# Edge counting, input normalization and node projection as one stage of a graph layer, with the edge keys written as step functions

## The diff under test

Groups are of 5 tiles and windows of 24 destinations. A key is no longer one-hot: ScalarE writes the sign of (column - key + 0.5) over 241 columns, TensorE sums that, and VectorE takes half the difference of neighbouring columns while it adds a group's sum to CT. GpSimd writes the source one-hots of three groups of four and VectorE those of the fourth in one instruction. Twelve groups are counted before and among the transposes of the normalized x, and two groups beside each of the first 26 of the 40 projection units. The rows of zeros are written at the start of attention.

```diff
-GROUP = 10
+GROUP = 5
-WIN = 48
+WIN = 24
 KEYS = NT * WIN
...
+    SLOTS = 4
+    BANKS = 4
...
-            sp.wait_ge(zeros_ready, 1)
-            sp.dma_start(s.slot_rows.rearrange("(i p) d -> p i d", p=P),
-                         zeros[:, :].unsqueeze(1).to_broadcast([P, SLOT_TILES, 2 * D])).then_inc(slots_zeroed, 16)
-            sp.wait_ge(slots_zeroed, 16)
...
+    def by_dve(self, g):
+        return g % 4 == 3
+    def pool_sources(self, pool, g):
+        if g >= self.SLOTS:
+            pool.wait_ge(self.group_used, g - self.SLOTS + 1)
+        for j in range(GROUP):
+            pool.tensor_scalar(self.src_slots(g)[:, j, :], self.iota[0:TILE_E, 0:P], self.table[0:TILE_E, g, 1, j:j + 1],
+                               None, ALU.is_equal).then_inc(self.src_onehots, 1)
+    def dve_sources(self, dve, g):
+        if g >= self.SLOTS:
+            dve.wait_ge(self.group_used, g - self.SLOTS + 1)
+        dve.tensor_tensor(self.src_slots(g), self.iota[0:TILE_E, 0:P].unsqueeze(1).to_broadcast([TILE_E, GROUP, P]),
+                          self.table[0:TILE_E, g, 1, :].unsqueeze(2).to_broadcast([TILE_E, GROUP, P]), ALU.is_equal
+                          ).then_inc(self.dve_onehots, 1)
+    def act_keys(self, act, g):
+        if g == 0:
+            act.wait_ge(self.keys_made, 1)
+        if g >= self.SLOTS:
+            act.wait_ge(self.group_used, g - self.SLOTS + 1)
+        for j in range(GROUP):
+            act.activation(self.key_slot(g * GROUP + j), self.iota[0:TILE_E, :], ACT.Sign,
+                           bias=self.table[0:TILE_E, g, 0, j:j + 1]).then_inc(self.key_steps, 1)
+    def dve_piece(self, dve, g):
+        ...
+        column = dve.value_load(self.window_i[0:1, g:g + 1, 0], min_val=0, max_val=N - 1)
+        dve.wait_ge(self.group_used, g + 1)
+        if g >= 1:
+            dve.wait_ge(self.added, g)
+        bank = self.sum_bank(g)
+        windows = lambda ap: ap.rearrange("p (c w) -> p c w", w=WIN)
+        upper = windows(self.upper[:, g % 2, :])
+        piece = self.s.CT[:, :, bass.ds(column, WIN)]
+        dve.scalar_tensor_tensor(out=upper, in0=windows(bank[:, 1:KEYS + 1]), scalar=0.5, in1=piece, op0=ALU.mult,
+                                 op1=ALU.add).then_inc(self.differed, 1)
+        dve.wait_ge(self.differed, g + 1)
+        dve.scalar_tensor_tensor(out=piece, in0=windows(bank[:, 0:KEYS]), scalar=-0.5, in1=upper, op0=ALU.mult,
+                                 op1=ALU.add).then_inc(self.added, 1)
+        if g + 3 < GROUPS_E and self.by_dve(g + 3):
+            self.dve_sources(dve, g + 3)
+    def pe_group(self, pe, g):
+        if g >= self.BANKS:
+            pe.wait_ge(self.added, g - self.BANKS + 1)
+        ...
+        for j in range(GROUP):
+            pe.wait_ge(self.key_steps, g * GROUP + j + 1)
+            ...
+            ins = pe.matmul(self.sum_bank(g)[:, 0:KEYS + 1], self.src_slots(g)[:, j, :], self.key_slot(g * GROUP + j),
+                            start=(j == 0), stop=(j == GROUP - 1))
+        ins.then_inc(self.group_used, 1)
...
+def count_and_project(nc, s, x_dram, xt, weights, att_src, att_dst, h_hi, h_lo, attention):
+    FIRST_GROUPS = 12
+    GROUPS_A_UNIT = 2
+    COUNT_UNITS = (GROUPS_E - FIRST_GROUPS) // GROUPS_A_UNIT
...
+        @block.scalar
+            for g in range(4):
+                count.act_keys(act, g)
+            act.wait_ge(variance_ready, 1)
+            act.activation(deviation[:, :], variance[:, :], ACT.Sqrt).then_inc(deviation_ready, 1)
+            split(0)
+            for g in range(4, 7):
+                count.act_keys(act, g)
+            for n in range(len(turns)):
+                high(n)
+                if n % 3 == 2 and 7 + n // 3 < FIRST_GROUPS:
+                    count.act_keys(act, 7 + n // 3)
+            for g in groups_of(0):
+                count.act_keys(act, g)
+            for n in range(heads * NT):
+                j, t = divmod(n, NT)
+                for g in groups_of(n + 1):
+                    count.act_keys(act, g)
+                act.wait_ge(summed, n + 1)
+                ...
+                act.activation(h_hi[:, t, j * cols:(j + 1) * cols], s.ps[n % 4][:, 0:cols], ACT.Copy,
+                               scale=1 / WSCALE).then_inc(hi_ready, 1)
...
+        @block.vector
+            for n in range(heads * NT):
+                j, t = divmod(n, NT)
+                for g in groups_of(n):
+                    count.dve_piece(dve, g)
+                if n == COUNT_UNITS:
+                    count.dve_end(dve)
+                ...
+                dve.wait_ge(hi_ready, n + 1)
+                (two products with the attention vectors and h_lo, as before)
...
+        @block.tensor
+            for n in range(heads * NT):
+                j, t = divmod(n, NT)
+                for g in groups_of(n):
+                    count.pe_group(pe, g)
+                ...
+                (18 matmuls of the unit, as before)
...
 (attention)
         @block.sync
         def _(sp):
+            sp.wait_ge(zeroed, 2)
+            for half in range(2):
+                sp.dma_start(s.slot_rows[:, half * D:(half + 1) * D].rearrange("(i p) d -> p i d", p=P),
+                             stack[:, 0:DC, :].rearrange("p c n -> p (c n)").unsqueeze(1)
+                             .to_broadcast([P, SLOT_TILES, D])).then_inc(slots_zeroed, 16)
             for n in range(3 * PAIRS):
                 i, m = divmod(n, 3)
                 if n < 2:
                     continue
                 sp.wait_ge(w_lo_ready, n - 1)
                 load_qkv(sp, w32, w_qkv, i, m, w_loaded[n % 2])
...
                 if n == LAST_MAX:
+                    dve.wait_ge(slots_zeroed, 32)
```

More of the change, by code:

```diff
@@ L325, in count_edges @@
[L325 to L336, removed]
@@ L369, in _ @@
[L369 to L382, removed]
@@ new lines, in __init__ @@
+        self.s = s
+        flat = parts_space[:, :, :].rearrange("p c n -> p (c n)").bitcast(I32)
+        part = lambda n, k: flat[:, n * 3 * TILE_E:(n + k) * 3 * TILE_E]
+        three = lambda ap: ap.rearrange("p (a e) -> p a e", a=3)
+        self.src_i, self.dst_i = three(part(0, 1)), three(part(1, 1))
+        self.part_i = [three(part(2 + i, 1)) for i in range(2)]
+        self.part_f = [three(part(4 + i, 1).bitcast(F32)) for i in range(3)]
+        self.key_space, self.src_space = key_space, src_space
@@ new lines, in __init__ @@
+        self.extent = sb("extent", [P, 6], F32)
+        self.least = sb("least", [1, GROUPS_E], F32)
+        self.greatest = sb("greatest", [1, GROUPS_E], F32)
+        self.span = sb("span", [1, GROUPS_E + 1], F32)
+        self.window_i = sb("window_i", [1, GROUPS_E + 1, 2], I32)
+        self.span_i = sb("span_i", [1, GROUPS_E + 1], I32)
+        self.base = sb("base", [P, GROUPS_E], F32)
+        self.table = sb("table", [P, GROUPS_E, 4, GROUP], F32)
+        self.mine = sb("mine", [P, 4, GROUP], F32)
@@ new lines, in __init__ @@
+        self.mark = sb("mark", [P, GROUP], F32)
+        self.iota_i = sb("iota_i", [P, KEYS + 1], I32)
+        self.iota = sb("iota", [P, KEYS + 1], F16)
+        self.upper = sb("upper", [P, 2, KEYS], F32)
+        self.loaded = sem("loaded")
+        self.iota_ready = sem("iota_ready")
+        self.dve_order = sem("dve_order")
+        self.parts_ready = sem("parts_ready")
+        self.parts_turned = sem("parts_turned")
+        self.extent_ready = sem("extent_ready")
+        self.extent_turned = sem("extent_turned")
@@ new lines, in __init__ @@
+        self.least_ready = sem("least_ready")
+        self.greatest_ready = sem("greatest_ready")
+        self.base_turned = sem("base_turned")
+        self.windows_ready = sem("windows_ready")
+        self.keys_made = sem("keys_made")
+        self.key_steps = sem("key_steps")
+        self.src_onehots = sem("src_onehots")
+        self.dve_onehots = sem("dve_onehots")
+        self.group_used = sem("group_used")
+        self.differed = sem("differed")
+        self.added = sem("added")
+        self.group_step = sem("group_step")
@@ new lines, in __init__, with link, key_slot @@
+        self.visit_step = sem("visit_step")
+        self.onehots_ready = sem("onehots_ready")
+        self.slots_used = sem("slots_used")
+        self.piece_added = sem("piece_added")
+        self.counted = sem("counted")
+        self.linked = 0
+    def link(self, dve, ins):
+        self.linked += 1
+        ins.then_inc(self.dve_order, 1)
+        dve.wait_ge(self.dve_order, self.linked)
+    def key_slot(self, n):
+        k = n % (self.SLOTS * GROUP)
+        return self.key_space[0:TILE_E, k // 2, (k % 2) * 256:(k % 2) * 256 + KEYS + 1]
@@ new lines, in src_slots, with sum_bank, load @@
+    def src_slots(self, g):
+        q = g % self.SLOTS
+        return self.src_space[0:TILE_E, GROUP * (q % 2):GROUP * (q % 2 + 1), (q // 2) * P:(q // 2 + 1) * P]
+    def sum_bank(self, g):
+        return self.s.ps[4 + g % self.BANKS]
+    def load(self, sp):
```

(175 more changed lines are left out.)

451 lines of the change are left out of this document (162 added, 289 removed).

## The computation

```python
def _gat_layer(x, src, dst, W, a_src, a_dst, bias, concat):
    N = x.shape[0]
    H, C = a_src.shape
    h = (x @ W).reshape(N, H, C)
    al_s = jnp.einsum('nhc,hc->nh', h, a_src)
    al_d = jnp.einsum('nhc,hc->nh', h, a_dst)
    e = jax.nn.leaky_relu(al_s[src] + al_d[dst], NEG_SLOPE)
    m = jax.ops.segment_max(e, dst, num_segments=N)
    ex = jnp.exp(e - m[dst])
    denom = jax.ops.segment_sum(ex, dst, num_segments=N)
    alpha = ex / (denom[dst] + 1e-16)
    ...
x = x + _L0_gnn_ref(_layernorm(x, axis=-1), edge_index, ...)
x = x + _L0_ffn_ref(_layernorm(x, axis=-1)[None], ...)[0]
```

## Baseline

| | |
|---|---|
| time, median of 3 | 2291.31 us (2290.48 to 2294.48) |
| the profiled execution's own time | 2289.79 us |
| its span in the trace | 2288.0 us |
| PE (TensorE matmul) busy | 1827.7 us, 80% |
| DVE (VectorE) busy | 1397.1 us, 61% |
| ACT (ScalarE) busy | 987.9 us, 43% |
| POOL (GpSimd) busy | 582.2 us, 25% |
| mean granted clock of TensorE | 0.894 of full speed |
| key one-hots, 320 on DVE | 104.7 us busy |
| source one-hots, 192 on POOL and 128 on DVE | 136.6 us and 36.6 us busy |
| counting matmuls, 640 of 240 columns | 102.0 us busy |

### Profiler output for the unedited kernel

How to read it: one execution, slowest core, us unless ns; L and a number is a source line. 1 busy time by engine, 2 the same in 40 slices (tenths; PEclk the granted TensorE clock), 3 DMA queues, 4 the chain that set the end, 5 groups by cost and what they waited for, 6 DMA issues and landing times. The chain is left out here.

```text
span 2288.0 us, 31829 instructions
## 1 busy us (share of the span) xinstructions
PE 1827.7 (80%) x11858; PEld 998.6 (44%) x11859; DVE 1397.1 (61%) x2638; ACT 987.9 (43%) x1685; POOL 582.2 (25%) x479
## 2 busy tenths in 40 slices
PE   5757996289999699859867989898999976329992
PEld 2323443145555356535533545454545434315661
DVE  8996554787777431159546677677767644636324
ACT  0003214287777320056420666656666841425430
POOL 6970000053333100004010233332324410530004
PEclk9998996589999899959977999999999988559996
DMA  6002100001110252012000000000000011168436
GB/s 259 1 29 74 47 1 0 21 5 34 36 33 31 86 174 70 1 61 63 28 27 13 17 15 15 8 15 8 8 1 1 1 42 38 60 233 288 171 111 223
DMA packets 75096, 134.28 MB, mean 59 GB/s; under 512 B 10582, under 2 KB 42838, under 8 KB 74944
## 3 DMA queue, kind: packets, MB, share of 16 engines
q1 hardware_dynamic: 68960, 105.84, 13.6%
q0 software_dynamic: 5984, 26.39, 3.5%
HBM read 85.37 MB, written 46.83 MB: 58 GB/s over the span
## 5 line engine op out<-in xcount | busy, mean ns | idle before, releaser
L1697 POOL TENSOR_TENSOR a_p_lo<-a_work,a_p_hi 128x832 f16<-128x832 f32 (+3 forms) x110 | 196.4, 1789 | 474.7 <-ACT a_p_hi L1821 474.7
L982 POOL TENSOR_TENSOR x<-g_work,g_p_hi 128x832 f16<-128x832 f32 (+1 forms) x60 | 111.8, 1864 | 477.6 <-ACT g_p_hi L977 477.6
L1867 DVE TENSOR_REDUCE a_maxima<-bank 128x1 f32<-128x418 f32 x360 | 197.8, 586 | 31.7 <-PE bank L1952 27.4
L1812 ACT ACTIVATE a_work<-bank 128x416 f32<-128x416 f32 (+2 forms) x360 | 165.8, 513 | 54.5 <-PE bank L1974 53.5
L1821 ACT ACTIVATE a_p_hi<-a_work 128x832 f16<-128x832 f32 (+2 forms) x180 | 161.6, 898 | 5.2
L74 PE MATMUL bank<-g_p_hi,h_hi 128*128 128x416 f16 (+1 forms) x480 | 163.6, 341 | 0.0
L76 PE MATMUL bank<-g_p_hi,h_lo 128*128 128x416 f16 (+1 forms) x480 | 163.1, 340 | 0.0
L75 PE MATMUL bank<-x,h_hi 128*128 128x416 f16 (+1 forms) x480 | 163.0, 340 | 0.0
L1952 PE MATMUL bank<-a_k,a_q 128*128 128x418 f16 x360 | 120.2, 363 | 47.2 <-DVE a_maxima L1867 32.9
L381 POOL TENSOR_SCALAR e_one_src<-e_iota,e_table 125x128 f16<-125x128 f16 x192 | 136.6, 730 | 18.4 <-DVE e_table L445 18.4
L570 PE MATMUL bank<-e_one_key,e_one_src 125*128 125x240 f16 x640 | 102.0, 270 | 38.0 <-DVE e_one_src L469 29.3
(11 more groups left out here) (341 smaller groups left out, 4792.0 us busy)
## 6 DMA issues: line engine op xcount, KB each, us to landing
x_w<-in_L_ffn_W SPq DMA_DIRECT2D x48, 384.0 KB, 4.1
slot_rows<-e_zeros SPq DMA_DIRECT2D x1, 10368.0 KB, 37.0
x_row<-slot_rows SPq DMA_DIRECT2D x27, 384.0 KB, 3.4
slot_out<-x_y SPq DMA_DIRECT2D x27, 384.0 KB, 2.4
x<-in_x SPq DMA_DIRECT2D x2, 3456.0 KB
qkv_w<-in_L_ffn_Wqkv SPq DMA_DIRECT2D x18, 384.0 KB, 3.5
w<-in_L_gnn_W SPq DMA_DIRECT2D x4, 1536.0 KB, 6.8
w<-in_L_gnn_W SPq DMA_DIRECT2D x16, 384.0 KB, 5.5
```

The lines of the kernel that those rows point to most:

```text
L982: pool.tensor_tensor(self.lo[:, u % 2, k:k + 2, 0:w], work, self.hi[:, u % 2, k:k + 2, 0:w], ALU.subtract).then_inc(self.lo_ready, 1)
L1697: eng.tensor_tensor(p_lo[0:r, n % RING, :, 0:w], work[0:r, n % RING, :, 0:w], p_hi[0:r, n % RING, :, 0:w], ALU.subtract).then_inc(lo_ready ...
L1812: ins = act.activation(work[0:r, n % RING, hd, 0:w], s.ps[2 * (n % 2) + hd][0:r, 0:w], ACT.Exp, scale=scale)
L1867: ins = dve.tensor_reduce(maxima[0:rows(t), hd * NT + t, g:g + 1], bank[0:rows(t), 0:BLOCKS[g][1]], AX.X, ALU.max)
```

## Forecast, written ahead of the run

The prediction took the fullest engine in each projection unit, about 5.2 us, to bound the merged stage. From 2291 us, minus 95 for the stage, plus 28 for the zeros and 6 for handoffs, it forecast 2230 us, 2204 to 2262.

## Measured

Change in run time: -2.7%.

| | before | after |
|---|---|---|
| time, median | 2292.7 us (2290.48 to 2294.48) | 2230.78 us (2228.82 to 2232.58) |
| ratio to before, 95% interval | 1 | 0.9731 (0.9718 to 0.9745) |
| span of the profiled execution | 2288.0 us | 2230.0 us |

What follows compares the result with a forecast made beforehand.

Steps and rivals of the forecast that it cites:

- the 6 us set aside for handoffs: Merged stage: 6 us added to the sum of 2224 for handoffs in the interleaving, giving 2230 us.
- the 2291 us of the sum: Whole kernel: the time before the change from which the sum starts, 2291 - 95 + 28 = 2224.
- The end of the merged stage: Counting, normalization and projection merged: ends near 22.5 + 50 + 135 + 54 = 262 us, 95 us earlier than 357 us.
- the early part: Start of the merged stage: twelve early groups, statistics, normalization and 18 transposes take about 50 us from 22.5 us.
- 14 units alone: End of the projection: the last 14 units, with no groups beside them, take 54 us.
- The bound of a shared unit: Projection unit with two groups: the fullest engine bounds it, about 5.2 us; 26 such units are 135 us.
- GpSimd's 5.3 us: Projection unit with two groups: GpSimd pays 7.5 x 0.71 = 5.3 us, less if VectorE's port use falls.
- ScalarE's price for the keys: Projection unit with two groups: ten Signs of 241 elements at 0.38 plus 0.6, 4.4 us on ScalarE.
- The zeros: Start of attention: the 10.4 MB write stands ahead of the third query/key/value weight load, about 28 us of stall.
- The way to slower: Merged stage: engines don't overlap inside a unit, 10 us each; stage ends at 387 us, time near 2350 us; slower 0.04.
- The unit's engine prices: Projection unit with two groups: TensorE 4.9 us, VectorE 4.3 us and some waits, ScalarE 4.4 us, GpSimd 5.3 us.

## Afterwards

### Why the prediction was right, and where two of its steps missed

The main cause of the measured 62 us is that 52 of 64 groups of edges are counted beside the projection, on engine time that the projection left idle (in 40 us of it VectorE was busy 22.95 us, ScalarE 8.62 us and GpSimd not at all). With the changed kernel's counting kept but put ahead of the projection, the kernel took 2301.8 us instead of 2230.8 us, and the projection ended 74.0 us later: the 52 groups took 109.0 us by themselves and gave back only 35.0 us of the projection. Some 10.5 of the stage's 84.5 us are left for all else: the cheaper groups, the normalization beside them and the missing barriers. This doesn't say that the old counting could have been interleaved as well; no run tried windows of 48 destinations beside the projection. Of the 84.5 us the zeros in attention took back 20.3 us, and 6.2 us were lost elsewhere, which leaves the 58.0 us between the two profiled executions (62 us by the medians).

The total was forecast at 2230 us and measured at 2230.8 us. An agreement this close is luck. The stage, with the 6 us set aside for handoffs counted in, gained 4.5 us less than forecast, and the zeros cost 7.7 us less. For 6.2 us the sum had no term: 3.1 us between the projection and attention and 3.1 us behind attention's first row maximum. The kernel before spanned 2288.0 us in its profile, 3.0 us less than the 2291 us of the sum.

- **The end of the merged stage: 262 us forecast, 272.5 us measured.** The sum was 50 us for the early part, 26 shared units (a projection unit with two groups beside it) of 5.2 us, and 14 units alone. From the first one-hot at 22.5 us, the twelve early groups, the statistics and the transposes took until 74.1 us, 52 us instead of 50 us. The 26 shared units took until 218.1 us, 144 us instead of 135 us. The last 14 took 54.4 us, as forecast. Most of the miss is the first shared unit, 11.9 us to its h_lo instead of 5.2 us: its ten counting matmuls took 3.6 us, as they had to wait for ScalarE's keys, and its matmuls of 512 columns lost 2.1 us to a TensorE clock at half speed. The sum had 6 us for all handoffs and nothing for the clock. The stage gained 84.5 us and not 95 us.
- **The bound of a shared unit.** The forecast took about 5.2 us, between TensorE's 4.9 us and GpSimd's 5.3 us. Measured was 5.28 us on average, but not for that reason. A plain unit is 4.92 us, on a TensorE without a hole. GpSimd's one-hots have a median of 604 ns, so the 7.5 of a plain unit need 4.5 us, not 5.3 us, and GpSimd waited 26.2 us for TensorE. With each counting matmul issued twice the plain unit became 5.96 us, exactly the 1.04 us that ten more cost. The missing part of the average are two weight splits, which cost 4.4 and 4.7 us and which the sum had no term for. At the first, VectorE splits for 3.4 us and writes its source one-hots late, TensorE idles 2.7 us, and its clock then stands at half speed for some 3 us.
- **ScalarE's price for the keys** was forecast at 0.38 us each and is 3.96/10 = 0.40 us back to back, so ScalarE's 4.4 us a unit was sized rightly.
- **The zeros: 28 us of stall forecast, 20.3 us measured.** The forecast had the write of zeros hold up attention's third query/key/value weight load, which stands behind it on the same queue. That mechanism was right: ScalarE waited 33.4 us for the third weight, and VectorE and TensorE with it. Issuing the two writes kept SyncE 10.4 us, so the load was issued at 1091.6 us. The second write landed 30.6 us after its issue, near 1112 us, and the load 23.3 us after its own, near 1115 us. With the zeros moved behind the fifth weight load, the first maximum came 35.1 us after the stage's first split, as in the kernel before, against 55.4 us, and the kernel took 2208.3 us. The term was too large because it left out what the kernel before already waited there: 8.4 us for GpSimd's constants and 3.8 us for that weight, in whose place the new wait stands.
- **The way to slower**, no overlap inside a unit, was refuted by the 4.92 us unit, which is TensorE's time alone.

The unit's engine prices did not say whether moving the keys to ScalarE was needed. It was not. With the keys written by VectorE as one-hots of the narrow windows and everything else interleaved as in the change, the kernel took 2224.3 us (ratio 0.9694, 0.9668 to 0.9719), no more than the change itself. The step functions written by ScalarE brought nothing measurable. But VectorE was then busy 38.46 of 40 us, so it had room for the keys of windows of 24 and hardly for more. TensorE's share of the narrower windows is worth 11 to 13 us: with every counting matmul issued twice, which gives it the columns of windows of 48, the kernel took 2241.9 us.

What stays open is how the remaining 10.5 us split between cheaper groups, overlap in the normalization and fewer barriers, since no run took these apart. Open too are the 3.1 us between the projection and attention. The stretch took 808.3 us instead of 805.2 us, and between 808.3 and 808.8 us in three other forms of the changed kernel, but 805.0 us with the counting matmuls doubled.

### What to carry to other kernels

When two stages run after each other and each fills a different engine, price a merged step by every engine's demand, and expect the full engine's time plus the rare long instructions (here a weight split of 3.4 us) that stop a producer. Before work is made cheaper in a merged step, see whether its engine is the full one: VectorE had room for the keys (of the narrower windows) that were taken from it. A transfer that was hidden in one stage needs a place behind the loads that its new stage starts with; moving these zeros by three loads was worth 22.5 us.

### What the runs showed of the hardware beyond the expected

TensorE's granted clock differed between executions whose instructions up to 72 us are the same. From 60 to 80 us the changed kernel had 0.67 and then 0.50 of full speed (1.2 GHz is 0.50, 2.4 GHz is 1.00). The kernel that counts everything ahead of the projection had 1.00 there. From 50 to 60 us the changed kernel was at 0.50 with TensorE 6.36 us busy, that other kernel at 1.00 with 6.25 us busy:

```profile
40.00:50.00 10.00, 6.12 (x26) 3.72 (x25) 9.05 (x16) 5.68 (x13) 10.00 (x12) 0.91 0.00 1
50.00:60.00 10.00, 6.36 (x25) 4.51 (x25) 8.40 (x14) 4.42 (x10) 8.16 (x11) 0.50 0.65 211
```

```profile
40.00:50.00 10.00, 6.94 (x26) 4.12 (x25) 9.04 (x17) 5.65 (x13) 10.00 (x12) 1.00 0.00 1
50.00:60.00 10.00, 6.25 (x25) 4.53 (x25) 8.39 (x14) 4.32 (x9) 8.14 (x11) 1.00 0.62 211
```

The changed kernel's first unit then ran at half speed until 82 us: ten matmuls of 512 columns came 0.43 us apart instead of 0.216 us, 2.1 us lost. The Trainium skill ("TensorE: Matmul & The Clock Gate", section "What's actually happening") says that a monitor sets the clock by how busy TensorE has been recently. The trace agrees in that the clock is 1.00 through 180 to 260 us, where TensorE is full all the time, and at half for a few us behind TensorE's idle 2.7 us at 114 us. But being full doesn't mean full speed at once. From 280 to 290 us, behind a stretch where it was busy 5.68 of 10 us, TensorE is busy all the time at 0.50:

```profile
280.00:290.00 10.00, 10.00 (x23) 4.50 (x22) 3.00 (x4) 4.37 (x8) 0.00 (x0) 0.50 0.00 0
```

And the rows from 50 to 60 us have the same 25 matmuls and nearly the same busy time at both clocks, so there the clock can't be told from the busy time of its own row.

GpSimd's one-hots have a median of 604 ns, but three of them took 3.6 us:

```profile
L390 POOL TENSOR_SCALAR h_hi<-e_iota,e_table x240: 592/604/3638, 22.4 to 205.6; 125x128 f16<-125x128 f16 x120
```

They start at 48.47, 112.15 and 165.78 us, each 0.2 us behind the start of a weight split of 3.4 us on VectorE (48.27, 111.96 and 165.60 us), and end 0.4 to 0.5 us behind its end. At the two later ones TensorE waited for VectorE's one-hots and not for GpSimd's.

Ten Sign instructions of ScalarE have a mean of 487 ns each and yet took 3.96 us together, and VectorE's keys have a mean of 304 ns and 0.23 us busy each. A group's mean overstates what a back-to-back instruction costs; the busy time or the distance of starts gives the price.
